# A two-layer graph kernel: the maximum over 25 source blocks, strided or by pairs of blocks

## The edit

The strided reduction over `sm` is replaced by seven elementwise maxima. Six blocks are compared with six, three times, into a new tile `top`; then three with three, and single blocks with single blocks. The first two of the three large ones stand before the third and the fourth mask; the other five stand where the reduction stood. Each waits for the one before it by a semaphore.

```diff
--- before.py
+++ after.py
@@ -70,6 +70,7 @@
 
 
 SG = [(0, 7), (7, 6), (13, 6), (19, 6)]
+TOPS = 6
 NSG = len(SG)
 RING = 4
 LOOP_FROM, LOOPS = 3, (NT - 4) // RING
@@ -255,6 +256,7 @@
 
         s4 = ExitStack()
         mx = sb(s4, "mx", [P, P])
+        top = sb(s4, "top", [P, 6 * P])
         mcol = sb(s4, "mcol", [P, 1])
         diag = sb(s4, "diag", [P, P])
         mbc = sb(s4, "mbc", [P, 2, P])
@@ -270,6 +272,7 @@
         gl = [sem(f"gl{k}") for k in range(RING)]
         s_ready, masked, mx_ready, mt_ready, m_ready, dg_ready, mb_ready, mbc_ready = (
             sem(n) for n in ("s_ready", "masked", "mx_ready", "mt_ready", "m_ready", "dg_ready", "mb_ready", "mbc_ready"))
+        topped = sem("topped")
         sub_done, exp_done, p_done, num_ready, rd_ready, pre_ready = (
             sem(n) for n in ("sub_done", "exp_done", "p_done", "num_ready", "rd_ready", "pre_ready"))
         pos_ready, pos_step, elu_exp, out_ready = (sem(n) for n in ("pos_ready", "pos_step", "elu_exp", "out_ready"))
@@ -893,6 +896,24 @@
                 V.scalar_tensor_tensor(out=part, in0=gl_sb[:, v, a * P:(a + n) * P], scalar=0.0, in1=part,
                                        op0=ALU.max, op1=ALU.mult).then_inc(p_done, 1)
 
+            def highest(t, v, k):
+
+                def block(n, count=1):
+                    return sm[:, v, n * P:(n + count) * P]
+
+                def best(n, count=1):
+                    return top[:, n * P:(n + count) * P]
+
+                step, last = ((best(0, 6), block(0, 6), block(7, 6)), (best(0, 6), best(0, 6), block(13, 6)),
+                              (best(0, 6), best(0, 6), block(19, 6)), (best(0, 3), best(0, 3), best(3, 3)),
+                              (best(2), best(2), block(6)), (best(0), best(0), best(1)))[k], TOPS * t + k
+                if k < 3:
+                    dve.wait_ge(masked, 2 + t * NSG + k + 2)
+                dve.wait_ge(topped, last)
+                if k == 0:
+                    dve.wait_ge(mx_ready, t)
+                V.tensor_tensor(*step, ALU.max).then_inc(topped, 1)
+
             def dve_step(t, v, turn):
                 now, before, two, three = live(t), live(t - 1), live(t - 2), live(t - 3)
                 v2, u3 = (v - 2) % RING, (v - 3) % 2
@@ -920,6 +941,7 @@
                 if two:
                     weigh(t - 2, v2, 1)
                 if now:
+                    highest(t, v, 0)
                     mask(t, v, 2)
                 if three:
                     dve.wait_ge(rd_ready, 2 * (t - 3) + 2)
@@ -930,12 +952,15 @@
                 if two:
                     weigh(t - 2, v2, 2)
                 if now:
+                    highest(t, v, 1)
                     mask(t, v, 3)
                 if two:
                     weigh(t - 2, v2, 3)
                 if now:
-                    dve.wait_ge(masked, 2 + (t + 1) * NSG)
-                    V.tensor_reduce(mx[:], sm[:, v, :].rearrange("p (h d) -> p d h", d=P), AX, ALU.max).then_inc(mx_ready, 1)
+                    for k in range(2, TOPS):
+                        highest(t, v, k)
+                    dve.wait_ge(topped, TOPS * t + TOPS)
+                    V.tensor_tensor(mx[:], top[:, 0:P], top[:, 2 * P:3 * P], ALU.max).then_inc(mx_ready, 1)
 
             for t in range(LOOP_FROM):
                 dve_step(t, t % RING, 0)
```

## What the kernel has to compute

```python
q = x @ Wq + bq; k = x @ Wk + bk; v = x @ Wv + bv
logits = jnp.sum(q[dst] * k[src], axis=-1) * scale
m = jax.ops.segment_max(logits, dst, num_segments=n)
ex = jnp.exp(logits - m[dst])
denom = jax.ops.segment_sum(ex, dst, num_segments=n)
agg = jax.ops.segment_sum((ex / denom[dst])[:, None] * v[src], dst, num_segments=n)
out = jax.nn.elu(agg + x @ Ws + bs)
```

## Where the time went without the edit

| | |
|---|---|
| median of 3 runs | 969.89 us |
| profiled execution | 969.4 us, span 967.6 us |
| last stage, from its first mask | 558.4 us to the end |
| VectorE (DVE) busy, whole span | 854.1 us (88%) |
| TensorE (PE) busy | 782.5 us (81%) |
| GpSimd (POOL) busy | 313.1 us (32%) |
| ScalarE (ACT) busy | 445.5 us (46%) |

### Profiler output for the unedited kernel

One profiled execution on the slowest core, in us unless ns is written; L12 is line 12 of the kernel. 1 busy time (PEld: TensorE's weight loads), 2 busy tenths in 40 slices (PEclk: granted clock), 3 DMA queues, 4 the chain that ended last, 5 costly groups with the idle time before them and its releaser, 6 DMA issues.

```text
span 967.6 us, 22890 instructions
## 1 busy us (share of the span) xinstructions
PE 782.5 (81%) x8696; PEld 664.9 (69%) x8696; DVE 854.1 (88%) x1034; ACT 445.5 (46%) x1008; POOL 313.1 (32%) x224
## 2 busy tenths in 40 slices
PE   0073799999999999999997878877978797878876
PEld 0052677777777777777775677877878797878866
DVE  6865999999999999999975478999998999999895
ACT  5843566666666666665663312323232323233233
POOL 5873000000000000000002324657565665657565
PEclk9996899999999999999998988999998999999898
DMA  9531113131313121222216101323232323233200
GB/s 226 149 105 50 70 70 135 68 135 68 135 68 135 68 122 81 110 93 89 114 76 262 70 1 69 117 96 138 74 138 73 141 70 141 94 118 118 94 4 10
DMA packets 19593, 96.65 MB, mean 100 GB/s; under 512 B 3010, under 2 KB 10924, under 8 KB 13036
## 3 DMA queue, kind: packets, MB, share of 16 engines
q1 hardware_dynamic: 14428, 89.19, 24.2%
q0 software_dynamic: 5136, 7.08, 3.1%
HBM read 52.05 MB, written 44.21 MB: 99 GB/s over the span
## 4 chain that ended last, share of the span: by engine, by line
POOL 28%; PE 27%; issue 26%; DVE 13%; ACT 2%; DMA 1%; DVEq 1%; POOLq 1%; ACTq 0%
POOL sm L447 20%; PE bank L1017 9%; PE bank L1007 6%; PE bank L1079 4%; PE bank L1077 4%; DVE kT L751 4%; DVE oh_key L847 3%; POOL chunk L418 3%; DVE oh_lo L842 2%; POOL win L424 2%; DVE oh_key L841 2%; PE bank L1111 1%; PE bank L1116 1%; POOL res L458 1%; POOL res L454 1%
## 5 line engine op out<-in xcount | busy, mean ns | idle before, releaser
L447 POOL TENSOR_TENSOR sm<-sm,mbc 128x896 f32<-128x896 f32 (+1 forms) x100 | 211.6, 2147 | 136.4 <-ACT mbc L624 136.4
L1079 PEld LDWEIGHTS bank<-oh_key,oh_lo 128*128 128x128 bf16 x3200 | 169.5, 98 | 48.1 <-issue 47.7
L1077 PE MATMUL bank<-oh_key,oh_lo 128*128 128x100 bf16 x1600 | 182.3, 209 | 16.3 <-DVE oh_key L847 14.7
L1077 PEld LDWEIGHTS bank<-oh_key,oh_lo 128*128 128x128 bf16 x1600 | 155.7, 97 | 53.2 <-ACT gst L577 28.7
L1142 PE MATMUL bank<-qT,kT 128*128 (+1 forms) x1250 | 172.4, 294 | 17.2 <-DVE sm L886 16.2
L1017 PE MATMUL bank<-wsb,hvb 128*128 128x512 f32 (+1 forms) x350 | 168.0, 562 | 19.6 <-DVE kT L751 19.3
L1079 PE MATMUL bank<-oh_key,oh_lo 128*128 128x50 bf16 x3200 | 182.9, 187 | 0.0
L577 ACT ACTIVATE gst<-bank 128x400 f32<-128x400 f32 x200 | 101.2, 506 | 163.0 <-PE bank L1079 163.0
L1142 PEld LDWEIGHTS bank<-qT,kT 128*128 128x128 f32 x1250 | 160.9, 207 | 22.2 <-DVE sm L886 16.2
L1152 PE MATMUL bank<-vals,sm 128*128 128x129 f32 x1250 | 169.4, 290 | 3.1 <-DVE sm L893 2.9
L1152 PEld LDWEIGHTS bank<-vals,sm 128*128 128x128 f32 x1250 | 161.4, 207 | 3.8 <-DVE sm L893 3.8
(11 more groups left out here) (114 smaller groups left out, 686.4 us busy)
## 6 DMA issues: line engine op xcount, KB each, us to landing
gt<-gst SPq DMA_DIRECT2D x25, 1600.0 KB, 5.4
gl_sb<-gt SPq DMA_DIRECT2D x25, 1600.0 KB, 6.6
records<-rec SPq DMA_DIRECT2D x1, 1612.0 KB, 6.2
out<-res SPq DMA_DIRECT2D x24, 64.0 KB, 1.5
chunk<-in_dst_rows,first_i POOLq DMA_INDIRECT x26, 3.8
win<-records,start_i POOLq DMA_INDIRECT x26, 2.8
dst_i<-in_dst SPq DMA_DIRECT2D x1, 403.0 KB, 5.5
dstn_i<-in_dst_next SPq DMA_DIRECT2D x1, 403.0 KB, 6.8
```

Of the source, the lines that this page charges most:

```text
L447: pool.tensor_tensor(part, part, mbc[:, v % 2:v % 2 + 1, :].to_broadcast([P, n, P]), ALU.subtract).then_inc(sub_done, 1)
L1077: T.matmul(cells, lo, oh_key[:, u, m, 0:2 * KEYS, i], start=True, stop=False, skip_group_check=True)
L1079: ins = T.matmul(cells[:, KEYS:2 * KEYS], lo, oh_key[:, u, m, (1 + w) * KEYS:(2 + w) * KEYS, i], start=False, stop=w == 2, skip_group_chec ...
```

## Timing with the edit

The edit cost 5.1% of the run time.

The changed kernel took 1019.47 us (median of 8 runs, 1017.24 to 1022.79), the kernel before 970.06 us (8 runs): a ratio of 1.0512, 95% interval 1.0496 to 1.0528. It is slower by some 49 us.

The account below looks back on a forecast made before the run. VectorE sets the last stage's pace; per tile, 1.3 us saved against 5.9 us waiting, 1.2 already waited and about 1 filling idle time: net about 2.3 us, some 50 us over 23 tiles. Predicted 1018 us, 8 in 10 between 948 and 1040.

Parts of the forecast that it names:

- Own work, 1.3 us less: VectorE, last stage: seven maxima come to 4.4 us per tile against 5.74 us strided, about 33 us less over 25 tiles.
- Of the 7.41 us that GpSimd's subtraction takes, 5.9 us become waiting: Per tile, two-SBUF-input maxima and GpSimd's pieces wait for each other; only 1 to 2 us still run beside VectorE.
- 1.2 us were waited already: Per tile, 1.2 us of the 5.9 us waiting already occurs before the change; weightings of 768 average 1.30 us.
- About 1 us fills idle time: Per tile, about 1 us of the new waiting fills VectorE's present idle time before the masks.
- Net 2.3 us a turn over 23 turns: Last stage: work saved against added waiting leaves about 2.3 us more per tile, some 50 us over 23 full tiles.
- The other side: Plain two-input maximum doesn't exclude GpSimd or keeps its turn: most of 33 us kept, near 942 us; chance of faster 0.24.

## Looking back

### Why the prediction was right

It gave 1018 us and slower; 1019.47 us was measured. **The main cause:** pairwise maxima with both inputs in SBUF and GpSimd's subtraction exclude each other, which the strided one-input maximum and the subtraction did not; each later maximum waits for the running piece of the subtraction. With GpSimd's subtraction cut to 8 columns a group the changed kernel took 887.48 us and the kernel before 921.56 us, so the change gains 34 us there and loses 49 us with the subtraction whole. With the running maximum in PSUM, so that all but the first maximum have one SBUF input, and the subtraction whole, the kernel took 894.55 us. That the second input counts, and not the output in SBUF, is seen in the masks: they have one input in PSUM, write to SBUF and keep 0.95 us beside the subtraction.

Point by point, in VectorE's time per tile:

- *Own work, 1.3 us less.* Somewhat high. With GpSimd's subtraction cut the strided maximum is 5.66 us, the seven maxima come to 113.4 / 25 = 4.54 us, and the semaphores between them leave about 0.2 us idle: 1.0 us less, or up to 0.2 us more than that, since a little waiting for GpSimd is left in the 4.54. The forecast's own terms (three of 0.93, 0.5, three of 0.3 and 0.1 for each of the four dependences at the end of the chain) add up to some 4.6 us and not to its 4.4. The whole kernel with the subtraction cut gained 34.1 us by the change, where the forecast had about 33, part of it from VectorE's idle time before the masks of 768 (8.8 us to 0.8 us).
- *Of the 7.41 us that GpSimd's subtraction takes, 5.9 us become waiting.* The mechanism is right, the size somewhat high. The seven maxima took 217.0 us in the changed kernel and 113.4 us with the subtraction cut, and the weightings 121.4 and 98.5 us: (103.6 + 22.9) / 25 = 5.1 us of waiting. Part of the difference is seen in the trace: sometimes VectorE starts a weighting just before GpSimd and the maximum behind it goes ahead as well, both unhindered at 0.95 us, and GpSimd waits for both.
- *1.2 us were waited already.* Right: the weightings of the kernel before took 127.0 us, and 97.7 us with the subtraction cut, (127.0 - 97.7) / 25 = 1.2 us.
- *About 1 us fills idle time.* A little high: VectorE's idle time before all masks fell from 25.0 to 6.8 us, about 0.7 us a tile.
- *Net 2.3 us a turn over 23 turns.* TensorE's transpositions of the maximum, once per turn, stand 18.0 us apart after the change and 15.7 us on average before it, over 22 turns. The terms by their measured sizes give 5.1 - 1.2 - 0.7 - 1.0 = 2.2 us. The forecast was 0.8 us too large in the waiting, and 0.3 us each in the work saved and the idle time filled, which offset most of it; its terms as they stand add up to 2.4 us, 55 us over 23 turns, where it wrote 2.3 and some 50. That the figure came within 1.5 us of the measured time is luck; the sign and the mechanism are not.
- *The other side: a plain maximum does not exclude GpSimd, or keeps its turn.* It does exclude it: 128 elements, 0.29 us of work, took 1.78 us behind a piece of the subtraction. It kept its turn only in some places, right behind a weighting (0.95 us).

The Trainium skill states this rule on the page "SBUF — State Buffer", section "Who interferes with whom": VectorE instructions with two SBUF inputs contend with GpSimd instructions that read SBUF, through a port pair that works as an exclusive lock, while on trn2 a reduction never contends. The traces agree: a two-input maximum of 768 elements took 2.05 us on average beside the subtraction and 0.95 us with it cut, and the strided reduction took 5.74 and 5.66 us.

What is not shown is how the turn is granted when a weighting ends and both engines want it: twice in the changed kernel GpSimd's subtraction began 0.2 us after the same weighting of the turn, and once the next maximum went ahead (0.95 us), once GpSimd did (2.83 us for the maximum). TensorE's mean granted clock in the last stage was 0.92 before and 0.89 after; what that alone is worth was not separated, but VectorE, with 438 busy of 458 us (its waits for GpSimd included), set the pace.

### What to carry to other kernels

Before an operation on VectorE is replaced, count the SBUF inputs of the old and the new one and look at what GpSimd does at that moment: a slow one-input pass can be cheaper than a fast two-input one. Behind GpSimd's subtraction the size of an operation hardly counted here (0.29 us of work took 1.78 us), so a tail of small two-input operations on the critical chain is a bad place for them. Where a running result can live in PSUM, one input leaves SBUF and the gain comes through: here 894.55 us against 970 us, with the maxima at 111.3 us in place of 217.0.

### What the runs showed of the hardware that was not expected

- A strided reduction of 128 x 3200 fp32 (stride 128 elements) takes 5.66 us, 1.77 ns an element; from PSUM, 128 x 512 with the same stride takes 0.69 us, 1.35 ns an element, as long as a contiguous two-input maximum of 512 (0.69 us). Whether the memory or the length makes the difference was not tested.
- GpSimd's pieces are held up as VectorE's operations are: the four pieces of a subtraction took 7.41 us with nothing in their way and 10.62 us in a turn of the changed kernel. The subtraction's busy time rose from 211.6 to 249.1 us by the change.
- Placing two maxima between the masks, in VectorE's wait for scores, was worth 40 us (1059.63 us with all of them at the end, 1019.47 us so) although each of them put the masks behind it back by 0.9 us: with all the maxima at the end VectorE stood idle for 47.0 us before the masks, with two between them for 2.9 us.
